# Keys-on-partition scores recomputed on TensorE with the row maximum as added contraction rows, in place of transposed probabilities

## What was changed

Probabilities are no longer normalised, transposed and copied. Once the 16 units of a stack have their maxima, these are turned by one transpose to rows, split into a high and a low part, and copied by three small transfers into rows 96 to 98 of the query stack; the key stack has constants there that add up to 1 / SCALE. A second matmul over 99 rows, with keys on partitions and up to 384 queries as moving columns, then gives the scores less the maximum, already turned. ScalarE takes their exp from PSUM into the tiles that the product with V reads, and GpSimd zeroes what lies outside the window. The first exp stays, for its row sums alone. Their reciprocals are widened to the 32 rows of each head, transposed, and multiplied into the output of a stack. The first block uses stacks from DRAM too, so all of q and k is stored and loaded. Every planned time in TIMES is new (that table, declarations of semaphores and some waits are left out below).

```diff
+SHIFTED = 3 * DK + 3
...
-RING = 10
 NSM = 4
-NKSTAGE, NQSTAGE = 2, 1
+NSTAGE = 3
+NPT = 4
...
+def query_tiles(blk, k):
+    return max(k - 1 - blk * TB, 0), min(k + 2 - blk * TB, TB)
+def heads_in_bank(blk, k):
+    q0, q1 = query_tiles(blk, k)
+    return min(BLK // (P * (q1 - q0)), HG)
+FILLS = [(st, k, h) for st in range(STACKS) for k in PV_TILES[st // GROUPS]
+         for h in range(0, HG, heads_in_bank(st // GROUPS, k))]
...
-        probs = at(36, "probs", [P, RING, 3 * P])
...
+        shift_rows = [at(38.5 + 0.5 * part, f"shift_{part}", [GROUP, P], F32R) for part in range(2)]
+        inv_wide = at(42, "inv_wide", [P, GROUP, DK])
+        o_norm, o_scale = at(40, "o_norm", [P, BLK]), at(42, "o_scale", [P, BLK])
...
-        o_t = [[at((102, 106, 110, 122)[g] + 2 * part, f"o_t{g}_{part}", [P, BLK], F32R) for g in range(GROUPS)]
+        probs_t = at(58, "probs_t", [P, NPT, HG * 3 * P])
...
+        def back_bank(kind, *args):
+            return bank[(3, 6)[back_number(kind, *args) % 2]]
...
+                        number = stage_number(*args)
+                        home = qk_scratch[q][:, g * P:g * P + P, half * BLK:half * BLK + BLK].rearrange("a p n -> p a n")
+                        sp.dma_start(home, stage[number % NSTAGE][:].bitcast(F32)).then_inc(stored[number % NSTAGE], 16)
...
                     elif kind == "load_stack":
                         st = args[0]
                         blk, g = divmod(st, GROUPS)
-                        for q in "qk":
-                            wait_stored(sp, q, stage_number(q, g, 1))
-                        sp.wait_ge(edge_stored, 16 * GROUPS)
-                        sp.wait_ge(scores, (st - 1) * GROUP if st > GROUPS + 1 else (st - GROUPS + 1) * GROUP * 2)
-                        for q, parts_of in (("q", (0, 0, 1)), ("k", (0, 1, 0))):
+                        if st >= 2:
+                            sp.wait_ge(filled, sum(f[0] <= st - 2 for f in FILLS))
+                        for job in [("q", g, blk)] + [("k", g, half) for half in range(blk + 1)]:
+                            wait_stored(sp, stage_number(*job))
+                        first, count = first_key(blk), (BLK, KEYS)[blk]
+                        for q, parts_of, a, n in (("q", (0, 0, 1), blk * BLK, BLK), ("k", (0, 1, 0), first, count)):
                             for r, part in enumerate(parts_of):
-                                src = qk_scratch[q][part, g * P:g * P + P, :]
-                                sp.dma_start(stack[st % 2][q][DK * r:DK * r + DK].bitcast(F32),
+                                src = qk_scratch[q][part, g * P:g * P + P, a:a + n]
+                                sp.dma_start(stack[st % 2][q][DK * r:DK * r + DK, :, 0:n].bitcast(F32),
                                              src.rearrange("(h p) n -> p h n", p=DK)).then_inc(got_stack[st % 2], 16)
+                    elif kind == "load_edge":
+                        st = args[0]
+                        if st >= 2:
+                            sp.wait_ge(filled, sum(f[0] <= st - 2 for f in FILLS))
+                        wait_stored(sp, stage_number("k", st, 1))
+                        for r, part in enumerate((0, 1, 0)):
+                            src = qk_scratch["k"][part, st * P:st * P + P, BLK:KEYS]
+                            sp.dma_start(stack[st % 2]["k"][DK * r:DK * r + DK, :, BLK:KEYS].bitcast(F32),
+                                         src.rearrange("(h p) n -> p h n", p=DK)).then_inc(got_edge[st % 2], 16)
+                    elif kind == "load_shift":
+                        st = args[0]
+                        sp.wait_ge(shifted, st + 1)
+                        for r, part in enumerate((0, 1, 0)):
+                            row_of = stack[st % 2]["q"][3 * DK + r:3 * DK + r + 1, :, :]
+                            sp.dma_start(row_of.rearrange("o h n -> o (h n)").bitcast(F32),
+                                         shift_rows[part][:].bitcast(F32)).then_inc(got_shift[st % 2], 16)
...
-                    elif kind == "norm":
-                        u = args[0]
-                        lo, hi = keys_of(unit(u)[2])
-                        p = probs[:, u % RING, lo:hi]
-                        pool.wait_ge(inverted, u // 2 + 1)
-                        pool.tensor_scalar(p, p, row_inv[:, u % RING:u % RING + 1], 1.0,
-                                           ALU.mult, ALU.mult).then_inc(normed, 1)
+                    elif kind == "trim":
+                        st, k = args
+                        blk = st // GROUPS
+                        q0, q1, width, _ = fill_parts(st, k, 0)
+                        pool.wait_ge(fill_exped, sum(f[:2] <= (st, k) for f in FILLS))
+                        mine = probs_t[:, slot_of(st, k), 0:HG * width].rearrange("p (h n) -> p h n", h=HG)
+                        for q in range(q0, q1):
+                            side = blk * TB + q - k
+                            if side:
+                                part = mine[:, :, (q - q0) * P:(q - q0 + 1) * P]
+                                last = pool.affine_select(out=part, in_=part, compare_op=ALU.is_ge, fill=0.0, base=0,
+                                                          pattern=[[0, HG], [-side, P]], channel_multiplier=side)
+                        last.then_inc(trimmed, 1)
+                    elif kind == "widen":
+                        st = args[0]
+                        if st:
+                            pool.wait_ge(o_normed, st)
+                        else:
+                            pool.wait_ge(job_full, nth("job", "tc", TB - 1))
+                        pool.wait_ge(inverted, st + 1)
+                        pool.tensor_copy(inv_wide[:].rearrange("p (t h) n -> p t h n", h=HG),
+                                         widened_from(st)).then_inc(widened, 1)
+                    elif kind == "o_lo":
+                        st = args[0]
+                        pool.wait_ge(o_hi, st + 1)
+                        pool.tensor_tensor(o_t[1][st % GROUPS][:], o_norm[:], o_t[0][st % GROUPS][:].bitcast(F32),
+                                           ALU.subtract).then_inc(o_split, 1)
...
-                        if u >= RING:
-                            act.wait_ge(transposed, u - RING + 1)
                         act.wait_ge(masked, u + 1)
-                        act.activation(probs[:, u % RING, lo:hi], neg_scores[:, u % NSM, lo:hi], ACT.Exp,
-                                       bias=neg_max[:, u % RING:u % RING + 1], scale=-1.0,
-                                       accum_out=row_sum[:, u % RING:u % RING + 1]).then_inc(exped, 1)
-                    elif kind == "move" and moved_by_act(args[0]):
-                        move_turned(act, args[0])
+                        act.activation(neg_scores[:, u % NSM, lo:hi], neg_scores[:, u % NSM, lo:hi], ACT.Exp,
+                                       bias=column_of(neg_max, u), scale=-1.0,
+                                       accum_out=column_of(row_sum, u)).then_inc(exped, 1)
+                    elif kind == "fill_exp":
+                        st, k, h = args
+                        _, _, width, count = fill_parts(*args)
+                        if args == FILLS[0]:
+                            act.wait_ge(job_full, max(nth("job", "tc", NT - 1), nth("job", "tx", TB - 1)))
+                            act.wait_ge(sel_turned, 1)
+                        if h == 0 and nth("pv", st, k) > NPT:
+                            act.wait_ge(pv_done, nth("pv", st, k) - NPT)
+                        act.wait_ge(filled, nth("fill", *args))
+                        act.activation(probs_t[:, slot_of(st, k), h * width:(h + count) * width],
+                                       back_bank("fill", *args)[:, 0:count * width], ACT.Exp,
+                                       scale=SCALE).then_inc(fill_exped, 1)
+                    elif kind == "spread_out":
+                        st = args[0]
+                        act.wait_ge(spread, st + 1)
+                        act.copy(o_scale[:], back_bank("spread", st)[:]).then_inc(spread_out, 1)
                     elif kind == "o_hi":
                         st = args[0]
-                        if st == 0:
-                            for last in range(GROUPS - NKSTAGE, GROUPS):
-                                wait_stored(act, "k", last)
                         if st == 1:
                             act.wait_ge(job_full, nth("job", "v", TB - 1))
                         if st == GROUPS:
                             act.wait_ge(out_full, TB)
-                        act.wait_ge(pv_done, nth("pv", st, PV_TILES[st // GROUPS][-1]))
-                        act.copy(o_t[0][st % GROUPS][:], o_bank[:]).then_inc(o_hi, 1)
+                        act.wait_ge(o_normed, st + 1)
+                        act.copy(o_t[0][st % GROUPS][:], o_norm[:]).then_inc(o_hi, 1)
...
+                for half in stack:
```

(190 more changed lines are left out.)

254 lines of the change are left out of this document (104 added, 150 removed), and 187 rows, old and new, of the table TIMES.

## The computation

```python
x = x + xattn(layernorm(x), ctx, ctx, ...)      # x, ctx: (8, 1024, 512)
x = x + ffn(layernorm(x), ...)

def xattn(Q, K, V, ...):
    q, k, v = Q @ Wq + bq, K @ Wk + bk, V @ Wv + bv    # to (B, 16 heads, 1024, 32)
    scores = einsum('bhqd,bhkd->bhqk', q, k) / sqrt(32)
    scores = where(abs(key - query) <= 128, scores, -1e9)
    out = einsum('bhqk,bhkd->bhqd', softmax(scores), v)
    return out.reshape(B, S, 512) @ Wo + bo

def ffn(x, expert_sel, keys, values, route_scale):     # 16 experts, 128 hidden units each
    p = sigmoid(x @ expert_sel.T)                      # top 4, divided by their sum
    hidden = relu(einsum('btd,edh->bteh', x, keys))
    values_all = einsum('bteh,ehv->btev', hidden, values)
    return weighted sum of the 4 chosen experts
```

## The kernel as it stood

| | before |
|---|---|
| median of 3 runs | 410.03 us (409.36 to 410.38) |
| span of the profiled execution, slowest core | 407.3 us (cores 403.9 to 407.3) |
| busy: TensorE, VectorE, ScalarE, GpSimd | 391.1, 274.5, 205.7, 182.2 us |
| mean granted clock of the slowest core | 0.989 |
| chain of waits: TensorE | 88% of the span |

### Its profile

The page is one execution under the profiler, slowest core; times in us unless marked ns, Lnnn a source line. Parts: engine busy times, 40 slices in busy tenths (PEclk is TensorE's granted clock), DMA queues, the critical chain, the costliest instruction groups (busy, mean ns, idle before and its releaser), DMA issues.

```text
span 407.3 us, 7067 instructions; the slowest of 8 cores (403.9 to 407.3 us)
## 1 busy us (share of the span) xinstructions
PE 391.1 (96%) x2246; PEld 301.8 (74%) x2246; DVE 274.5 (67%) x706; ACT 205.7 (51%) x505; POOL 182.2 (45%) x229
## 2 busy tenths in 40 slices
PE   7999979998899998999999999999999999999996
PEld 5878757665757766767777876877888888888884
DVE  3763767666766786787887654685976655555665
ACT  3353785557678687777776742132323332332220
POOL 2402274342344458933656576133555445444530
PEclk9999989999899999999999999999999999999999
DMA  7953443000247676751112152111433633332302
GB/s 207 242 172 104 154 117 95 0 2 2 87 124 197 151 201 156 208 134 43 53 53 77 30 178 61 43 54 52 112 97 102 183 104 103 105 102 83 100 0 103
DMA packets 38451, 42.69 MB, mean 105 GB/s; under 512 B 3328, under 2 KB 23808, under 8 KB 38416
## 3 DMA queue, kind: packets, MB, share of 16 engines
q1 hardware_dynamic: 37552, 40.68, 35.7%
q10 hardware_dynamic: 864, 1.57, 1.0%
HBM read 34.90 MB, written 6.82 MB: 102 GB/s over the span
## 4 chain that ended last, share of the span: by engine, by line
PE 88%; DMA 3%; DVE 2%; issue 2%; ACT 2%; POOL 1%; DVEq 0%; ACTq 0%; POOLq 0%
PE bank L1140 22%; PE bank L1165 20%; PE bank L1006 10%; PE bank L1063 9%; PE bank L1015 6%; PE bank L1102 6%; PE bank L1083 5%; PE bank L1047 3%; PE bank L1028 2%; PE bank L997 2%; DMA x<-x_dram 2%; PE bank L968 2%; PE bank L1120 1%; DMA c_in<-ctx_dram 1%; POOL wv_lo L653 1%
## 5 line engine op out<-in xcount | busy, mean ns | idle before, releaser
L944 DVE SCALAR_TENSOR_TENSOR x<-bank,gates,x 128x512 f32<-128x512 f32 x128 | 90.9, 745 | 52.4 <-PE bank L1165 52.1
L667 POOL TENSOR_SCALAR probs<-probs,row_inv 128x384 f32<-128x384 f32 (+1 forms) x128 | 71.4, 573 | 83.9 <-DVE row_inv L862 83.4
L730 ACT ACTIVATE probs<-neg_scores,neg_max 128x384 f32<-128x384 f32 (+1 forms) x128 | 74.9, 589 | 10.3 <-DVE neg_max L853 10.3
L853 DVE CUSTOM_DVE_ANT_0 neg_scores<-bank,window 128x384 f32<-128x384 f32 (+1 forms) x128 | 63.7, 516 | 11.6 <-PE bank L1047 7.3
L685 POOL TENSOR_TENSOR values_lo<-raw_expert,values_hi 128x512 fp32r<-128x512 f32 x32 | 41.3, 1290 | 45.1 <-ACT values_hi L769 45.1
L512 ACT COPY probs_t<-bank 128x384 f32<-128x384 f32 (+1 forms) x94 | 40.3, 454 | 37.5 <-PE bank L1063 35.2
L1063 PE MATMUL bank<-ident,probs 128*128 128x128 f32 x352 | 55.8, 281 | 3.3 <-POOL probs L667 2.4
L685 POOL TENSOR_TENSOR keys_lo<-raw_expert,keys_hi 128x512 fp32r<-128x512 f32 x32 | 41.4, 1293 | 39.0 <-ACT keys_hi L769 39.0
L1063 PEld LDWEIGHTS bank<-ident,probs 128*128 128x128 f32 x352 | 41.6, 143 | 18.7 <-issue 11.4
L777 ACT ACTIVATE active_hi<-bank 128x512 fp32r<-128x512 f32 x32 | 19.1, 597 | 65.0 <-PE bank L1140 44.0
L1165 PE MATMUL bank<-values_hi,active_hi 128*128 128x512 f32 x128 | 51.1, 399 | 0.3 <-DVE x L944 0.2
(11 more groups left out here) (125 smaller groups left out, 664.5 us busy)
## 6 DMA issues: line engine op xcount, KB each, us to landing
raw_expert<-L_ffn_keys_dram SPq DMA_DIRECT2D x32, 256.0 KB, 2.9
raw_expert<-L_ffn_values_dram SPq DMA_DIRECT2D x32, 256.0 KB, 2.6
stack_k<-k_scratch SPq DMA_DIRECT2D x12, 320.0 KB, 7.6
stack_q<-q_scratch SPq DMA_DIRECT2D x12, 256.0 KB, 4.4
c_in<-ctx_dram SPq DMA_DIRECT2D x4, 512.0 KB, 9.1
x_in<-x_dram SPq DMA_DIRECT2D x4, 512.0 KB, 9.2
k_scratch<-k_stage SPq DMA_DIRECT2D x4, 512.0 KB, 3.7
q_scratch<-q_stage SPq DMA_DIRECT2D x4, 512.0 KB, 7.1
```

Source lines behind the costliest of these rows:

```text
L667: pool.tensor_scalar(p, p, row_inv[:, u % RING:u % RING + 1], 1.0, ALU.mult, ALU.mult).then_inc(normed, 1)
L730: act.activation(probs[:, u % RING, lo:hi], neg_scores[:, u % NSM, lo:hi], ACT.Exp, bias=neg_max[:, u % RING:u % RING + 1], scale=-1.0, ac ...
L853: dve.tensor_tensor_reduce(out=neg_scores[:, u % NSM, lo:hi], in0=bank[score_ring(u)][:, lo:hi], in1=window[:, lo:hi], scale=-SCALE, scala ...
L944: dve.scalar_tensor_tensor(out=x2[blk][:, t, :], in0=bank[value_ring(n * TB + t)][:], scalar=gates[:, blk, t, e:e + 1], in1=x2[blk][:, t, ...
```

## A guess before measuring

The prediction took TensorE to bound the kernel, with 88% of the chain of waits. From 410 us it took 15 us of TensorE work and added 2 us of new waits, for 397 us, range 387 to 408.

## On the chip

The edit cost 6.5% of the run time.

The kernel became slower: 436.75 us (median; 434.72 to 439.64) against 409.74 us for the kernel before on the same chip, a ratio of 1.0645 (95% interval 1.0613 to 1.0678). The profiled execution spans 436.7 us on its slowest core, against 407.3.

The account below looks back on a forecast made before the run.

Parts of the forecast that it names:

- 2 to 3 us of new waits: Waits expected at the second exps, the transfers of the maxima and where the first stacks come from DRAM: 2 to 3 us.
- the second exps: On ScalarE, about 40 to 240 us: 104 exps of 384 or 512 columns, 481 to 616 ns each, estimated 56 us.
- a slower end: Strongest way to slower: 6 us lost at the start, two in each of eight stacks, for 417 us; chance of slower 0.10.
- The saving on TensorE: In the stage from about 40 to 240 us, TensorE was to lose 37 + 2 - 20 - 4 = 15 us of work.
- The second scores: Added matmuls on TensorE, 45,056 columns over eight stacks at 0.44 ns a column: an estimated 20 us more.
- The transposes of probabilities: Removed from TensorE: 352 transposes at 104 ns each, 9% of the chain of waits, about 37 us less.
- the first block's scores: On TensorE, 12 us in three products were to become stacked at 8 to 10 us: 2 us less.
- ScalarE would be nearly full and hold TensorE: ScalarE was to get 20 us more work, becoming nearly full; before, one stretch had it busy 15.8 of 20 us.
- GpSimd's zeroing: GpSimd was to trade the normalisation for the zeroing; no time was given.

## Looking back

### Why the prediction was wrong

The prediction was 397 us, from 15 us less work on TensorE and 2 to 3 us of new waits. The kernel took 436.75 us against 409.74, and the two profiled executions differ by 29.4 us. By the starts of the matmuls, TensorE's work fell by 9.7 us (362.2 to 352.5) and what it lost in waits, gaps and a lower clock rose by 39.0 us (45.1 to 84.1).

**The main cause** is that q and k of the first block now go through DRAM, on the one queue that also brings the weights, the tokens and the stacks, under an order that places steps ahead of their transfers. The core moved 53.1 MB in place of 42.7, and 8.4 in place of 3.7 MB between 40 and 80 us, where transfers kept their engines 0.78 to 0.96 busy. The stores of k landed there after 13.2 us (median), where those of the kernel before took 3.7. One of them held ScalarE, which may not reuse its buffer until the store has landed, for 7.1 us, and TensorE waited 14.4 us for loads of stacks, where it had waited for none. The parts were taken away one after another. The first step moved four fills of constants (2.19 us each) from VectorE's start to later places. It brought no gain: ScalarE then stood 13 us for the query weights in place of 3.2, and the kernel took 440.3 us. From there:

- With the stores of q and k cut from 512 to 32 KB (all but the first two), and the loads reading the two pieces that are stored whole, the kernel took 425.5 us, 14.8 less. No run cut the stores and kept the waits for them.
- With the rounding of the query weights put later, it took 421.7 us, 3.8 less. In the kernel with all its transfers and its full computation this one change gave 12.1 us (440.3 to 428.2).
- With the loads of stacks 2 to 7 cut to a quarter, it took 416.7 us, 5.0 less.

These are 23.6 of the 30 us between 440.3 us and the kernel before. The other direction was shown too: with the loads of the first two stacks issued from 31.8 us on in place of 39.2, the last of these kernels became 12.4 us slower, as ScalarE stood 23.4 us in one piece for a small store behind them, 15 us until SyncE could issue it and 8.3 until it landed. The rule that the loads of a stack wait for the landing of its stores is not a cause by itself: loads of pieces stored long before gave nothing while the stores stayed whole (443.1 against 440.3 us).

**The step that failed** is the 2 to 3 us of new waits. I had put them at the second exps, at the transfers of the maxima and where the first stacks come from DRAM. They were of size only in the last place: 14.4 us for loads of stacks, against 1.1 us for the second exps and next to nothing for the maxima. I did not add up the bytes per stretch, in a stretch (40 to 80 us) where transfers had kept their engines 0.2 to 0.4 busy, and did not follow what else stands in the same queue and in ScalarE's order. For a slower end I had named 6 us of waits at the start and 2 in each of the eight stacks, 22 in all, for 417 us; both places were right, but what TensorE lost rose by 39 us, 17 of them by 80 us. The clock was in no term either. It was granted at 0.50 of full, 1.2 GHz, from 60 to 72 us, and fell there while TensorE stood 6.6 us without a matmul. Over the whole span it was at half for 39.3 us in place of 8.8. The wider spacing of the matmuls that began in these stretches, counted up to twice that at the full clock, comes to 12.8 us, against 2.9 before. So an estimated 10 of the 39 us are the clock's, behind the waits; no run separates the two.

**The saving on TensorE** was right in kind and too large: 9.7 us, not 15. The second scores, put at 20 us, are 64 matmuls of 384, 64 of 256 and 32 of 128 columns; at 175, 118 and about 100 ns that is 22. The transposes of probabilities, put at 37, are 352 at 109 ns, 38.4. The miss is in the first block's scores, where I saw 2 us less in the shares of the chain of waits. In three products on 32 rows each, four heads follow one another within a few ns and cost about 45 ns a matmul of 384 columns, 7.8 us in all; stacked, 64 matmuls at 175 and 118 ns cost 10.3, so 2.5 more. The chain's 12 us for them had held waits.

**That ScalarE would be nearly full and hold TensorE** was unfounded: its second exps took 51.2 us (estimated 56), and TensorE waited 1.1 us for them. GpSimd's zeroing took 34.8 us where the normalisation took 71.4. Rows of the page after:

```profile
L801 ACT ACTIVATE probs_t<-bank 128x384 f32<-128x384 f32 (+1 forms) x104 | 51.2, 531 | 15.2 <-PE bank L1125 14.4
...
L716 POOL TENSOR_SCALAR_AFFINE_SELECT probs_t<-probs_t 128x512 f32<-128x512 f32 x56 | 34.8, 635 | 61.6 <-ACT probs_t L801 61.6
...
L1125 PE MATMUL bank<-stack_q,stack_k 99*128 99x256 f32 (+2 forms) x160 | 36.6, 318 | 1.4 <-ACT probs_t L801 1.1
```

**What stays open.** With all these taken away the kernel still stood at 416.7 us, 6.6 over the kernel before, and TensorE lost 16 us more than before: 10 of them by 80 us, 1 to 2 between 80 and 200 us, and 4 to 5 after it. The trace of this kernel shows most of the first 10 (start, length, engine, line):

```profile
53.21 1.22 PE L1113 MATMUL bank<-stack_k,stack_q 96*128 96x256 f32 x4 [5.02 <-DMA stack_k<-k_scratch]
58.14 2.20 PE L1113 MATMUL bank<-stack_k,stack_q 96*128 96x384 f32 x5 [3.71 <-DVE neg_max L936]
```

```profile
55.43 2.19 DVE L872 MEMSET stack_k<- 2x2560 f32 x1 [0.59 <-issue]
57.66 0.42 DVE L936 CUSTOM_DVE_ANT_0 neg_scores<-bank,window 128x256 f32<-128x256 f32 x1
```

TensorE stood 5.0 us for the loads of the first stack and, four matmuls later, 3.7 us for VectorE's first maxima, as VectorE was just filling one of the moved constants. So the constants, 2.19 us each, cost time at their new place too. No run took these two away: of the two meant for the first loads, one filled the stacks by GpSimd, which stopped VectorE for 8 us, and the other is the one with the earlier loads. The part after 200 us, 7.5 us in the changed kernel itself, consists of small gaps (the waits that the trace shows there are 0.7 us together); whether they come from the new order of attention, no run shows.

### What to carry to other kernels

Before work is traded for a round trip through DRAM, add up the bytes of each stretch of the timeline, those already there included, and list what waits in the same queue and on the same ring of buffers; a store whose buffer an engine needs again is on that engine's path. In a static order a step placed ahead of its transfer stops everything behind it on an in-order engine, so its place is to be taken from measured landings. Here the table of planned times left 5.5 us from the issue of the query weights' load to their rounding; the load took 10.5 us, and 14.5 with the constants moved. In the kernel before, where it took 11.2 us, the table had left 14.5 to 17.2. When a mended fault does not move the time, look for the wait behind it: what moving the constants freed, the wait for the query weights took.

### What the runs showed of the hardware

A GpSimd fill stopped a VectorE operation. One tensor_scalar on 128x512, 534 ns as a rule, took 8208 ns, in a kernel in which GpSimd filled the stacks: from the first of its four `memset` instructions (1.8 and 2.2 us each) to the end of the last. The four followed one another with next to no gap. The Trainium skill, SBUF — State Buffer, section "SBUF: two separate sides", calls the port pair that the two share an exclusive lock: whichever starts first gets it for its whole instruction, and the other fully blocks. The full block agrees with the 8208 ns. By the records the VectorE operation began 0.03 us ahead of the first `memset` and was blocked all the same, which is too close to tell which had the ports first; that it lasted over four instructions in a row is what the run adds. It was seen once.

A fill of 3 or 2 partitions with 2560 elements each took VectorE 2192 ns in either case; one of 128 partitions with 512 elements each took it 480 ns. So for these fills the time goes with the length of a row, not with the number of partitions. GpSimd took 2225 ns for 96 partitions with 2560 elements each.
